# First stage of a graph attention and expert kernel: one statistics pass for two norms, transposes a projection ahead, edge preparation in eight parts

## The chip, the cores and the metric

One core of a Trainium2 chip runs the whole program. The metric is the device time of one execution in microseconds (us); the figure of a kernel is the median of its runs. All arrays are float32 unless said.

## What is computed

The reference is a graph attention layer followed by a mixture-of-experts layer, over 6250 nodes of width 256 and 100000 edges sorted by destination. What matters here is its beginning, the projections that attention later gathers from:

```
x0 = layernorm(x)                         # no gain; kept, it is h0 below
xn = layernorm(x0) * ln1_g + ln1_b        # the layer's own first norm
q, k, v = xn @ Wq + bq, xn @ Wk + bk, xn @ Wv + bv
scores  = <q[dst], k[src] + ef @ We + be> * scale * edge_weight
attn    = segment_softmax(scores by dst);  out = segment_sum(attn * v[src])
x1 = x0 + alpha * (out @ Wo + bo);  ... feed-forward, x + the layer, then the experts
```

Both norms use eps = 1e-5. The variance of `x0` is var / (var + eps), so the second norm of `x` can also be written from the first one's mean and variance: (x - mean) / sqrt(var * (1 + eps) + eps * eps).

## The kernel before

Nodes go in 49 tiles of 128 rows, four tiles to a group: groups 0 to 11 have four tiles, group 12 has one. The first stage takes `x` to `h0_rows` (the first norm), `q_rows` and `kv_rows` in HBM. The edge stage (102 chunks of 1024 edges) gathers from them, and the node and expert stages follow. The order on every engine is written out by hand with semaphores, and each engine runs its instructions in the order written. The first stage runs so:

- SP (DMA queue) loads `x` of group 0 into the single buffer `xb`, nine projection loads (`proj_ld`: Wq, Wv, Wk, the biases, `be`, ln1) and 15 constants. Then, group by group, it stores `h0` of group g+1 (`h0_out`, L486), loads `x` of group g+2 (`x_tiles`, L453), and stores q and k/v of the four tiles of group g (`qkv_out`, L492 and L493). Each issue waits for its semaphore, so what is written behind `h0_out` is not issued ahead of it.
- DVE (VectorE) runs per turn: `rows_normed(g+1)` (statistics L1233, L1236, L1238 of `xb`; wait for the power; four `tensor_scalar` L1243 that write `h0`), `add_bias` (L1282) of tiles 0 and 1 of group g, `first_norm(g+1)` (the same statistics of `h0`, the power again, four `tensor_scalar` that write `xn`), `add_bias` of tiles 2 and 3.
- `add_bias` reads the projection from PSUM and writes one of two buffers `qkv[:, t % 2]`, so it waits until the stores of the tile two before it have landed (`qkv_stored[t % 2]`).
- POOL (GpSimd) computes (var + eps) ** -0.5 for a group, L694, twice a turn.
- PE (TensorE) transposes the four tiles of `xn` (L965), waits for ACT's copy of them to the one buffer `xT` (L799), then does four projections of 768 columns (L990) into two PSUM places; a projection waits for the `add_bias` of the tile two before it.
- ACT (ScalarE) first issues 19 DMAs (edge indices and weights, We, and zeroed rows), then the copies.
- Between group 0 and the loop, DVE prepares the edges in one piece, L1307 to L1351: casts, the packed edge rows `pk`, the windows and the path flag. ACT then stores `pk` to `epack` and the 16-bit destinations to `dst16` (L804, L805).
- The weights `wqkv` are scaled in place by ln1_g after the shift (ln1_b @ W, L974) has been formed from the unscaled ones; all of this comes ahead of the first transposes.
- The edge stage starts when the last q, k and v rows and the packed edges have landed.

Of the kernel before, what the change touches and what calls it, by code (L numbers as in the profile page):

```python
# [20 lines left out]
GROUPS = TILES // GT  # L21
GC = FF // P
# [57 lines left out]
def gnn_moe_program(nc, x, src, dst, ef, ew, Wq, bq, Wk, bk, Wv, bv, We, be, Wo, bo, g1, b1n, g2, b2n,  # L80
# [13 lines left out]
    with ExitStack() as ctx:  # L94
# [34 lines left out]
        half = sb("half", [P, GT])  # L129
# [5 lines left out]
        ve = sb("ve", [P, GT])  # L135
        rs = sb("rs", [P, GT])
# [18 lines left out]
        shift_cols = xT[:, :, 0:P]  # L155
# [55 lines left out]
        hot_e = [hots[:, (2 + u) * EC:(3 + u) * EC].rearrange("p (j n) -> p j n", j=CH) for u in range(2)]  # L211
        attn_T, x1_T, x3_T = (across_of(hots, j) for j in range(3))
# [79 lines left out]
        shift_ps = sem("shift_ps")  # L292
        pool_const = sem("pool_const")
# [156 lines left out]
        def _(sp):  # L450
# [56 lines left out]
            h0_out(GROUPS, 1)
            qkv_out(GROUPS - 1, GT)
# [157 lines left out]
        def _(pool):  # L666
# [33 lines left out]
            rstd(2 * GROUPS, 1)  # L700
            rstd(2 * GROUPS + 1, 1)
# [37 lines left out]
            power = 2 * (GROUPS + 1)  # L739
# [35 lines left out]
        def _(act):  # L775

            act.wait_ge(pool_const, 10)
            for d_t, s_t in ((src_i, src), (dst_i, dst), (ews, ew)):
                v = flat(s_t[0:(P - 1) * RUN], P - 1)
                act.dma_start(d_t[0:A_SPLIT, :], v[0:A_SPLIT, :]).then_inc(edge_ld, 16)  # L780
                act.dma_start(d_t[A_SPLIT:P - 1, :], v[A_SPLIT:P - 1, :]).then_inc(edge_ld, 16)
                act.dma_start(d_t[P - 1:P, 0:TAIL], flat(s_t[(P - 1) * RUN:E], 1)).then_inc(edge_ld, 16)
# [14 lines left out]
            def qkv_group(g, nt):  # L797
                act.wait_ge(xT_ps, g + 1)
                nc.scalar.copy(xT[:, :, 0:nt * P].rearrange("p k (t n) -> p t k n", n=P),  # L799
                               bank(0, 2)[:, 0:nt * 2 * P].rearrange("p (t k n) -> p t k n", k=2, n=P)).then_inc(xT_ready, 1)  # L800

            qkv_group(0, GT)
            act.wait_ge(pack_ready, 1)
            act.dma_start(epack[:, :].rearrange("(p r) f -> p r f", p=P), pk).then_inc(pack_stored, 16)  # L804
            act.dma_start(dst16[:].rearrange("(p r) -> p r", p=P), d16).then_inc(pack_stored, 16)  # L805
            with act.Fori(1, GROUPS) as g:
                qkv_group(g, GT)
            qkv_group(GROUPS, 1)
# [152 lines left out]
        def _(pe):  # L961
# [8 lines left out]

            pe.wait_ge(shift_ready, 1)
            for c0, c1 in ((0, 512), (512, 3 * D)):
                for k in range(2):
                    last = nc.tensor.matmul(ps[:, 2 * 512 + c0:2 * 512 + c1], shift_cols[:, k, :], wqkv[:, k, c0:c1], start=k == 0, stop=k == 1)  # L974
            last.then_inc(shift_ps, 1)


            def qkv_group(g, nt):
                pe.wait_ge(xn_ready, g + 1)
                transposes(xn, nt, 0).then_inc(xT_ps, 1)  # L980
                pe.wait_ge(xT_ready, g + 1)
                for t in range(nt):
                    n = g * GT + t
                    if not (isinstance(g, int) and g == 0 and t < 2):

                        pe.wait_ge(qkv_ready, n - 1)
                    o_ = (2 + 2 * (t % 2)) * 512
                    for c0, c1 in ((0, 512), (512, 3 * D)):
                        for k in range(2):
                            last = nc.tensor.matmul(ps[:, o_ + c0:o_ + c1], xT[:, k, t * P:(t + 1) * P], wqkv[:, k, c0:c1],  # L990
                                                    start=k == 0, stop=k == 1)
                    last.then_inc(qkv_ps, 1)

            qkv_group(0, GT)

            pe.wait_ge(first_ready, 1)
            nc.tensor.matmul(bank(6)[:, 0:NCH], ones[0:NCH, :], first_diag[:, :], start=True, stop=True)
            for f in range(3):
                last = nc.tensor.matmul(bank(7)[0:1, f * P:f * P + NCH], first[:, f:f + 1], ident[0:NCH, 0:NCH], start=True, stop=True)
            last.then_inc(first_ps, 1)  # L1000

            with pe.Fori(1, GROUPS) as g:
                qkv_group(g, GT)
            qkv_group(GROUPS, 1)
# [218 lines left out]
        def _(dve):  # L1223
# [6 lines left out]
            def norm(src_t, nt):  # L1230

                for t in range(nt):
                    step(nc.vector.bn_stats(st[:, t, :], src_t[:, t, :]))  # L1233
# [4 lines left out]
                norms.step(nc.vector.tensor_scalar(ve[:, 0:nt], mv[:, 0:nt, 1], EPS, None, ALU.add))  # L1238
                dve.wait_ge(rstd_ready, norms.base + norms.n)

            def scale_rows(dst_t, src_t, nt, signal=None):
                for t in range(nt):
                    ins = nc.vector.tensor_scalar(dst_t[:, t, :], src_t[:, t, :], mv[:, t, 0:1], rs[:, t:t + 1], ALU.subtract, ALU.mult)  # L1243
                    if signal and t == nt - 1:
                        ins.then_inc(signal, 1)
                    else:
                        step(ins)
                steps.wait()

            def affine(t_, nt, ln, signal=None):  # L1250
                link(nc.vector.tensor_tensor(t_[:, 0:nt, :], t_[:, 0:nt, :], ln[:, 0:1, :].to_broadcast([P, nt, D]), ALU.mult))
                ins = nc.vector.tensor_tensor(t_[:, 0:nt, :], t_[:, 0:nt, :], ln[:, 1:2, :].to_broadcast([P, nt, D]), ALU.add)
                if signal:
                    ins.then_inc(signal, 1)
                else:
                    link(ins)


            def rows_normed(g, nt):
                dve.wait_ge(x_ld, 16 * (g + 1))  # L1260
                norm(xb, nt)
                if not (isinstance(g, int) and g == 0):
                    dve.wait_ge(h0_stored, 16 * g)
                scale_rows(h0, xb, nt, h0_ready)

            def first_norm(g, nt):

                dve.wait_ge(h0_ready, g + 1)
                norm(h0, nt)
                if not (isinstance(g, int) and g == 0):  # L1270
                    dve.wait_ge(xT_ps, g)
                scale_rows(xn, h0, nt, xn_ready)

            def add_bias(g, tiles):
                for t in tiles:
                    n = g * GT + t
                    dve.wait_ge(qkv_ps, n + 1)
                    if not (isinstance(g, int) and g == 0 and t < 2):

                        dve.wait_ge(qkv_stored[t % 2], 2 * 16 * (g * (GT // 2) + t // 2))  # L1280
                    o_ = (2 + 2 * (t % 2)) * 512
                    nc.vector.tensor_tensor(qkv[:, t % 2, :], ps[:, o_:o_ + 3 * D], bqkv[:, :], ALU.add).then_inc(qkv_ready, 1)  # L1282
# [11 lines left out]
            step(nc.vector.tensor_tensor(bqkv[:, :], ps[:, 2 * 512:2 * 512 + 3 * D], bqkv[:, :], ALU.add))  # L1294
            for k in range(2):
                step(nc.vector.tensor_scalar(wqkv[:, k, :], wqkv[:, k, :], ln1[:, 0, k:k + 1], None, ALU.mult))
            steps.wait()
            first_norm(0, GT)
            rows_normed(1, GT)
            add_bias(0, (0, 1))  # L1300
            first_norm(1, GT)
            add_bias(0, (2, 3))


            dve.wait_ge(pool_const, 10)
            dve.wait_ge(edge_ld, 16 * N_EDGE)
            step(nc.vector.tensor_copy(dwin[:, :], dwin_i[:, :]))  # L1307
            step(nc.vector.tensor_copy(dstf, dst_i))
            step(nc.vector.tensor_copy(dprev, dprev_i))
            step(nc.vector.memset(pk[:, :, 6:8], 0.0))  # L1310
# [487 lines left out]
```

## Time and profile before

| | us |
|---|---|
| median of 3 runs (2429.93 to 2432.61) | 2431.56 |
| the profiled execution | 2430.44 |
| its span, first to last instruction | 2428.7 |
| busy PE, DVE, ACT, POOL over the span | 2033.7, 1750.9, 1112.9, 1152.9 |
| end of the last `add_bias` of the first stage | 208.7 |
| first gather of the edge stage | 216.0 |

The profile is of one execution. Busy times overlap between engines; a stage's time is what its slowest chain of waits takes. The first stage is 9% of the span, and only it is edited. A DMA row shows the issue on its queue, not the transfer.

### The profile page before, as it was taken

To read this page: it belongs to the slowest core of one execution; us is meant where nothing else is said; L and a number is where in the kernel's file an instruction comes from. 1 tells how busy PE (TensorE), PEld (TensorE's weight loads), DVE (VectorE), ACT (ScalarE), POOL (GpSimd) and SP (SyncE) were. 2 spreads that over 40 slices of the span, in tenths; PEclk is the share of its full clock that TensorE was granted. 3 is DMA by queue.
4 is the path that set the end of the run, shared out by engine and by line. 5 is a ranking of instruction groups with operands and counts; after the bars stand their busy time and mean duration, and the time that the engine had idled before them with its cause. 6 is when DMAs were issued, how large, how long until landed. Compare 5 with 4: busy or idle time off the path is not lost.

```text
span 2428.7 us, 35725 instructions
## 1 busy us (share of the span) xinstructions
PE 2033.7 (84%) x9433; PEld 1633.4 (67%) x9433; DVE 1750.9 (72%) x3142; ACT 1112.9 (46%) x2116; POOL 1152.9 (47%) x1126
## 2 busy tenths in 40 slices
PE   4886888888888888888888659999999749999994
PEld 2554667777777777677767536666666638888884
DVE  5774999999999999999999725555555534444442
ACT  0002677777767777777777412222222113333331
POOL 1113776666666666666766001222222324444442
PEclk7998899999999999999999869999999969999997
DMA  6665888888888888888888252222222134444445
GB/s 193 215 204 204 280 283 263 251 264 259 257 267 252 267 263 256 263 252 258 263 259 268 69 180 66 79 79 79 80 79 66 42 99 72 70 71 79 71 71 141
DMA packets 243603, 427.18 MB, mean 176 GB/s; under 512 B 45167, under 2 KB 151560, under 8 KB 243129
## 3 DMA queue, kind: packets, MB, share of 16 engines
q0 software_dynamic: 86496, 241.66, 34.9%
q1 hardware_dynamic: 148696, 169.81, 22.2%
q10 hardware_dynamic: 8321, 14.63, 1.8%
q8 instruction: 41, 0.67, 0.1%
q14 instruction: 49, 0.40, 0.1%
HBM read 346.04 MB, written 86.34 MB: 178 GB/s over the span
## 4 chain that ended last, share of the span: by engine, by line
PE 46%; DVE 30%; issue 16%; POOL 2%; ACT 2%; DMA 1%; ACTq 1%; DVEq 0%; SPq 0%; POOLq 0%
PE ps L1199 8%; PE ps L1209 8%; PE ps L1066 8%; PE ps L1171 7%; DVE arena L1461 7%; PE ps L1146 7%; DVE S L1465 7%; DVE arena L1500 5%; DVE arena L1452 5%; PE ps L1156 2%; ACT hots L927 2%; DVE Mm L1493 2%; PE ps L965 1%; PE ps L1164 1%; PE ps L1189 1%
## 5 line engine op out<-in xcount | busy, mean ns | idle before, releaser
L734 POOL DMA_INDIRECT arena<-kv_rows,epk x816 | 786.1, 963 | 360.0 <-issue 241.9
L1099 PE MATMUL ps<-arena,hots 128*128 128x264 f32 x1632 | 422.8, 417 | 111.1 <-issue 105.6
L1099 PEld LDWEIGHTS ps<-arena,hots 128*128 128x128 f32 x1632 | 327.8, 206 | 182.9 <-issue 124.2
L1066 PE MATMUL ps<-q_win,hots 128*128 128x256 f32 x1632 | 393.7, 396 | 0.0
L1066 PEld LDWEIGHTS ps<-q_win,hots 128*128 128x128 f32 x1632 | 314.4, 198 | 49.1 <-issue 3.5
L770 POOL DMA_INDIRECT sum_rows<-arena,to_node x112 | 193.9, 1731 | 254.0 <-DVE arena L1758 202.7
L694 POOL TENSOR_TENSOR rs<-ve,half 128x3 f32<-128x3 f32 (+2 forms) x60 | 54.1, 901 | 546.3 <-DVE ve L1573 379.5
L868 ACT ACTIVATE far_e<-iota,negrel 128x128 bf16<-128x128 f32 x816 | 248.8, 390 | 0.0
L1452 DVE TENSOR_TENSOR arena<-arena,ps 128x2048 f32<-128x2048 f32 x102 | 232.1, 2275 | 22.4 <-DMA arena<-kv_rows,epk 19.9
L1461 DVE TENSOR_TENSOR arena<-arena,ps 128x1024 f32<-128x1024 f32 x204 | 240.2, 1215 | 6.1 <-PE ps L1066 6.1
L1465 DVE TENSOR_REDUCE S<-arena 128x64 f32<-128x2048 f32 x102 | 233.0, 2284 | 1.8
L1500 DVE TENSOR_TENSOR arena<-arena,ps 128x2048 f32<-128x2048 f32 x102 | 232.4, 2279 | 0.3 <-ACT ps L876 0.3
L955 ACT ACTIVATE arena<-ps,b_st 128x256 f32<-128x256 f32 x224 | 106.0, 473 | 272.3 <-PE ps L1199 272.3
L861 ACT ACTIVATE hots<-far_n,ones 128x1024 f32<-128x1024 bf16 x102 | 222.3, 2179 | 3.9
L1199 PE MATMUL ps<-arena,hots 128*128 128x256 f32 x896 | 205.4, 383 | 1.3 <-ACT arena L947 1.3
L1209 PE MATMUL ps<-hots,arena 128*128 128x256 f32 x896 | 202.5, 379 | 0.0
L1199 PEld LDWEIGHTS ps<-arena,hots 128*128 128x128 f32 x896 | 171.9, 192 | 25.8 <-ACT arena L947 2.0
L1146 PE MATMUL ps<-hots,w 128*128 128x384 f32 (+1 forms) x544 | 176.4, 482 | 14.7 <-ACT hots L927 14.7
L927 ACT COPY hots<-ps 128x768 f32<-128x768 f32 (+1 forms) x51 | 39.4, 773 | 325.4 <-PE ps L965 299.1
L1209 PEld LDWEIGHTS ps<-hots,arena 128*128 128x128 f32 x896 | 166.0, 190 | 20.3
L1171 PE MATMUL ps<-w,arena 128*128 128x256 f32 x784 | 178.6, 389 | 0.0
L1754 DVE TENSOR_TENSOR arena<-ps,arena 128x512 f32<-128x512 f32 x56 | 38.7, 692 | 189.1 <-PE ps L1209 189.1
(212 smaller groups left out, 2732.5 us busy)
## 6 DMA issues: line engine op xcount, KB each, us to landing
efb<-in_edge_attr SPq DMA_DIRECT2D x102, 256.0 KB, 4.5
dst_row<-dst SPq DMA_DIRECT2D x102, 256.0 KB, 4.6
arena<-xs_rows SPq DMA_DIRECT2D x56, 260.0 KB, 3.3
acc_rows<-osb SPq DMA_DIRECT2D x102, 132.0 KB
arena<-kv_rows,epk POOLq DMA_INDIRECT x816, 4.4
q_win<-q_rows SPq DMA_DIRECT2D x102, 128.0 KB
kv_rows<-early SPq DMA_DIRECT2D x49, 256.0 KB, 2.3
arena<-in_L_ffn_W ACTq DMA_DIRECT2D x16, 512.0 KB, 10.3
```

The costliest lines, as they stand in the source:

```text
L734: pool.indirect_dma_start(kv[2 * r + u][:, j, :], None, kv_rows[:, :], bass.IndirectOffsetOnAxis(ap=epk[:, r, u, j, 0:1].bitcast(i32), axi ...
L868: ins = nc.scalar.activation(far_e[:, j * P:(j + 1) * P], iota[:, :], ACT.Abs, bias=negrel[:, r, u, j:j + 1])
L1066: last = nc.tensor.matmul(bank(Q_BANK + 2 * n, 2)[:, j * D:(j + 1) * D], hot_n[u][:, n * (CH // 2) + j, :], q_win[:, u, :], start=True, st ...
L1099: last = nc.tensor.matmul(bank(SEG_BANK)[:, 0:ACC], hot_e[u][:, j, :], kv[2 * r + u][:, j, 0:ACC], start=j == 0, stop=j == CH - 1)
L1146: last = nc.tensor.matmul(bank(4 + c % 2)[:, 0:n * P], w1[:, k, c * P:(c + 1) * P], x1_T[:, k, 0:n * P], start=k == 0, stop=k == 1)
L1171: last = nc.tensor.matmul(bank(6, 2)[:, t * D:(t + 1) * D], hid_nd[:, c, t * P:(t + 1) * P], w2[:, c, :], start=c == 0, stop=c == GC - 1)
L1199: last = nc.tensor.matmul(bank(c)[:, 0:MT], m1_st[i % 2][:, k, c * P:(c + 1) * P], xs_T[i % 2][:, k, :], start=k == 0, stop=k == 1)
L1209: last = nc.tensor.matmul(bank(5 + i % 2)[:, t * D:(t + 1) * D], hid[i % 2][:, c, t * P:(t + 1) * P], m2_st[i % 2][:, c, :], start=c == 0, ...
L1452: nc.vector.tensor_tensor(keys, keys, bank(EP_BANK)[:, u * CH * DH:(u + 1) * CH * DH].rearrange("p (j d) -> p j d", j=CH).unsqueeze(2) .to ...
L1461: nc.vector.tensor_tensor(keys, keys, bank(Q_BANK + 2 * n, 2).rearrange("p (j n) -> p j n", j=CH // 2), ALU.mult).then_inc(q_used, 1)
L1465: pairs.step(nc.vector.tensor_reduce(S[:, r, u * CH * H:(u + 1) * CH * H].rearrange("p (h j) -> p j h", h=H), kv[2 * r + u][:, :, D:2 * D] ...
L1500: nc.vector.tensor_tensor(values, values, weight_ps[:, u, :, :].unsqueeze(3).to_broadcast([P, CH, H, DH]), ALU.mult).then_inc(pv_done, 1)
```

## The change

- The statistics are taken once, of `xb`. From them DVE forms two columns, var + eps and var * (1 + eps) + eps * eps, and POOL raises both (8 values a row for a full group) in one instruction. `rows_normed` writes `xn` from `xb` first, then `h0` from `xb`. `first_norm` is gone.
- DVE's turn is now: statistics of group g+1, `add_bias` of tile 0, `rows_normed(g+1)`, `add_bias` of tiles 1, 2, 3, then one part of the edge preparation (turns 1 to 8).
- The transposes of group g+1 stand on PE ahead of the last projection of group g, and ACT copies them to one of two buffers `xT_st`.
- The scaled weights `w_in` have a place of their own, so projection 0 goes ahead of the shift, and the shift matmuls behind it.
- ACT waits for `shift_ready` before it issues its 19 DMAs. The stores to `epack` and `dst16` stand behind the copy of group 10 (`PACKED`).
- The loops are written out turn by turn. SP's order is unchanged.

```diff
 # SP
+            for g in range(GROUPS + 1):
+                h0_out(g, group_tiles(g))
+                if g < GROUPS:
+                    x_tiles(xb, g + 1, group_tiles(g + 1), x_ld)
+                if g >= 1:
+                    qkv_out(g - 1, GT)
...
 # POOL
-            with pool.Fori(0, GROUPS) as g:
-                rstd(2 * g, GT)
-                rstd(2 * g + 1, GT)
+            for g in range(GROUPS + 1):
+                rstd(g, 2 * group_tiles(g))
...
 # ACT
             act.wait_ge(pool_const, 10)
+            act.wait_ge(shift_ready, 1)
...
+            for g in range(GROUPS + 1):
+                rows_across(g)
+                if g == PACKED:
+                    act.wait_ge(pack_ready, 1)
+                    act.dma_start(epack[:, :].rearrange("(p r) f -> p r f", p=P), pk).then_inc(pack_stored, 16)
+                    act.dma_start(dst16[:].rearrange("(p r) -> p r", p=P), d16).then_inc(pack_stored, 16)
...
 # PE
+            rows_across(0)
+            pe.wait_ge(w_scaled, 1)
+            projections(0, 0)
             pe.wait_ge(shift_ready, 1)
...
+            for g in range(GROUPS):
+                for t in range(1 if g == 0 else 0, GT - 1):
+                    projections(g, t)
+                rows_across(g + 1)
+                projections(g, GT - 1)
+                if g == FIRSTS:
+                    pe.wait_ge(first_ready, 1)
...
 # DVE
+            def rows_normed(g):
+                nt = group_tiles(g)
                 dve.wait_ge(rstd_ready, norms.base + norms.n)
+                if g >= 1:
+                    dve.wait_ge(xT_ps, g)
                 for t in range(nt):
+                    ins = nc.vector.tensor_scalar(xn[:, t, :], xb[:, t, :], mv[:, t, 0:1], rs[:, nt + t:nt + t + 1], ALU.subtract, ALU.mult)
+                ins.then_inc(xn_ready, 1)
+                if g >= 1:
                     dve.wait_ge(h0_stored, 16 * g)
+                for t in range(nt):
+                    ins = nc.vector.tensor_scalar(h0[:, t, :], xb[:, t, :], mv[:, t, 0:1], rs[:, t:t + 1], ALU.subtract, ALU.mult)
+                ins.then_inc(h0_ready, 1)
                 dve.wait_ge(h0_ready, g + 1)
...
+            def add_bias(g, t):
+                n = g * GT + t
+                dve.wait_ge(qkv_ps, n + 1)
+                if n >= 2:
+                    dve.wait_ge(qkv_stored[t % 2], 2 * 16 * (g * (GT // 2) + t // 2))
...
+            for g in range(GROUPS):
+                rows_stats(g + 1)
+                add_bias(g, 0)
+                rows_normed(g + 1)
+                for t in range(1, GT):
+                    add_bias(g, t)
+                edge_setup(g)
+            add_bias(GROUPS, 0)
```

## Rows read from the trace of the kernel before

**Rows 1.** Windows: each engine's busy us (instructions), granted clock, DMA share, GB/s.

```profile
90.00:106.00 16.00, 14.43 (x50) 8.51 (x49) 12.31 (x35) 1.01 (x1) 2.01 (x2) 1.00 0.56 186
```

**Rows 2.** Timeline of one turn: start us, us, engine, line, operation.

```profile
112.45 1.40 DVE L1233 BATCH_NORM_STATS2 st<-norms 128x6 f32<-128x256 f32 x4
...
114.61 1.01 POOL L694 TENSOR_TENSOR rs<-ve,half 128x4 f32<-128x4 f32 x1 [5.46 <-DVE ve L1238]
115.75 1.38 DVE L1243 TENSOR_SCALAR norms<-norms,mv,rs 128x256 f32<-128x256 f32 x4 [1.22 <-POOL rs L694]
...
117.32 0.38 SPq L486 DMA_DIRECT2D h_rows<-norms  x1
...
123.87 1.09 PE L965 MATMUL ps<-ident,norms 128*128 128x128 f32 x8 [0.39 <-DVE norms L1243]
123.88 1.97 DVE L1282 TENSOR_TENSOR early<-ps,early 128x768 f32<-128x768 f32 x2
...
125.77 1.40 DVE L1233 BATCH_NORM_STATS2 st<-norms 128x6 f32<-128x256 f32 x4
126.14 10.66 PE L990 MATMUL ps<-early,norms 128*128 128x512 f32 x32 [1.18 <-ACT norms L799]
```

**Rows 3.** POOL's powers by shape, first 212 us: busy us, mean ns.

```profile
L694 POOL TENSOR_TENSOR rs<-ve,half 128x4 f32<-128x4 f32 x24 | 24.2, 1009 | 159.5 <-DVE ve L1238 159.5
L694 POOL TENSOR_TENSOR rs<-ve,half 128x1 f32<-128x1 f32 x2 | 1.1, 549 | 7.3 <-DVE ve L1238 7.3
```

**Rows 4.** Timeline: h0 of a turn, and the add that waited for stores.

```profile
142.44 1.38 DVE L1243 TENSOR_SCALAR norms<-norms,mv,rs 128x256 f32<-128x256 f32 x4 [1.22 <-POOL rs L694]
...
150.72 2.02 DVE L1282 TENSOR_TENSOR early<-ps,early 128x768 f32<-128x768 f32 x2 [0.41 <-DMA kv_rows<-early]
```

**Rows 5.** Windows, as Rows 1: the transfers behind Rows 2's h0 store.

```profile
118.00:120.50 2.50, 2.50 (x9) 1.44 (x8) 2.14 (x6) 0.00 (x0) 0.00 (x0) 1.00 0.87 239
120.50:122.50 2.00, 2.00 (x7) 0.99 (x6) 0.74 (x7) 0.00 (x0) 1.01 (x1) 1.00 0.93 282
122.50:124.50 2.00, 1.61 (x11) 1.16 (x10) 1.93 (x5) 0.00 (x0) 0.00 (x0) 1.00 0.90 338
```

**Rows 6.** Timeline of the start, up to the first projections.

```profile
4.15 0.40 ACTq L780 DMA_DIRECT2D arena<-in_src  x1
...
13.62 0.29 DVE L1288 TENSOR_SCALAR norms<-ones,ln 128x128 f32<-128x128 f32 x1 [3.64 <-DMA beb<-in_L_gnn_be]
...
19.25 1.28 ACT L799 ACT_TABLE_LOAD   x1 [19.25 <-issue]
...
28.47 13.43 PE L990 MATMUL ps<-early,norms 128*128 128x512 f32 x32 [1.10 <-ACT norms L799]
```

**Rows 7.** Timeline: edge preparation's first row, and the statistics right behind it.

```profile
43.89 0.17 DVE L1307 CAST dwin<-dwin_i 102x35 f32<-102x35 int32 x1
...
58.62 1.40 DVE L1233 BATCH_NORM_STATS2 st<-norms 128x6 f32<-128x256 f32 x4 [0.23 <-DVE slow_i L1351]
```

**Rows 8.** Timeline of the queues: store of epack, next store of h0.

```profile
56.13 0.34 ACTq L804 DMA_DIRECT2D epack<-arena  x1
...
63.51 0.40 SPq L486 DMA_DIRECT2D h_rows<-norms  x1
```

**Rows 9.** DMA queues, 62.0 to 64.2 us: packets, MB, share of 16 engines.

```profile
q10 hardware_dynamic: 32, 0.80, 87.4%
```

**Rows 10.** DMA issues, first 60 us: KB each, median us to landing.

```profile
epack<-arena ACTq DMA_DIRECT2D x1, 3136.0 KB, 8.9
```

**Rows 11.** Timeline: the last add of the first stage.

```profile
207.76 0.96 DVE L1282 TENSOR_TENSOR early<-ps,early 128x768 f32<-128x768 f32 x1 [2.57 <-PE ps L990]
```

**Rows 12.** Windows, as Rows 1: three neighbouring stretches of the edge stage.

```profile
259.50:262.90 3.40, 0.91 (x7) 0.56 (x5) 3.40 (x3) 3.37 (x9) 2.49 (x4) 1.00 0.80 231
...
262.90:266.40 3.50, 3.45 (x8) 2.76 (x9) 3.50 (x2) 3.39 (x3) 2.59 (x4) 0.51 0.98 320
266.40:270.00 3.60, 3.60 (x24) 3.24 (x24) 3.56 (x4) 0.64 (x2) 2.73 (x3) 1.00 0.91 290
```

More of the change, by code:

```diff
@@ L21 @@
 GROUPS = TILES // GT
+FIRSTS, PACKED = 5, 10
 GC = FF // P
@@ L128, in gnn_moe_program @@
         fold_b1 = sb("fold_b1", [P, GC])
-        half = sb("half", [P, GT])
+        half = sb("half", [P, 2 * GT])
         ebase = sb("ebase", [P, GT])
@@ L737, in _ @@
                 pair_slots(pool, slot)
-            power = 2 * (GROUPS + 1)
+            power = GROUPS + 1
             def scatter(g):
@@ L969, in _, with rows_across, projections @@
             pe.wait_ge(pool_steps, 9)
+            def rows_across(g):
+                pe.wait_ge(xn_ready, g + 1)
+                if g >= 1:
+                    pe.wait_ge(xT_ready, g)
+                transposes(xn, group_tiles(g), 0).then_inc(xT_ps, 1)
+            def projections(g, t):
+                n = g * GT + t
+                pe.wait_ge(xT_ready, g + 1)
+                if n >= 2:
+                    pe.wait_ge(qkv_ready, n - 1)
+                o_ = (2 + 2 * (t % 2)) * 512
+                for c0, c1 in ((0, 512), (512, 3 * D)):
+                    for k in range(2):
+                        last = nc.tensor.matmul(ps[:, o_ + c0:o_ + c1], xT_st[g % 2][:, k, t * P:(t + 1) * P], w_in[:, k, c0:c1],
+                                                start=k == 0, stop=k == 1)
+                last.then_inc(qkv_ps, 1)
+            rows_across(0)
+            pe.wait_ge(w_scaled, 1)
+            projections(0, 0)
             pe.wait_ge(shift_ready, 1)
@@ L973, in _ @@
                 for k in range(2):
-                    last = nc.tensor.matmul(ps[:, 2 * 512 + c0:2 * 512 + c1], shift_cols[:, k, :], wqkv[:, k, c0:c1], start=k == 0, stop=k == 1)
+                    last = nc.tensor.matmul(ps[:, 6 * 512 + c0:6 * 512 + c1], shift_cols[:, k, :], wqkv[:, k, c0:c1], start=k == 0, stop=k == 1)
             last.then_inc(shift_ps, 1)
[L978 to L1004, printed above, removed]
+            for g in range(GROUPS):
[5 more added lines that the diff above has]
+                    pe.wait_ge(first_ready, 1)
+                    nc.tensor.matmul(bank(6)[:, 0:NCH], ones[0:NCH, :], first_diag[:, :], start=True, stop=True)
+                    for f in range(3):
+                        last = nc.tensor.matmul(bank(7)[0:1, f * P:f * P + NCH], first[:, f:f + 1], ident[0:NCH, 0:NCH], start=True, stop=True)
+                    last.then_inc(first_ps, 1)
+            projections(GROUPS, 0)
             pe.wait_ge(const_ld, 16 * N_CONST)
@@ L1237, in norm @@
                 steps.wait()
-                norms.step(nc.vector.tensor_scalar(ve[:, 0:nt], mv[:, 0:nt, 1], EPS, None, ALU.add))
+                step(nc.vector.tensor_scalar(ve[:, 0:nt], mv[:, 0:nt, 1], EPS, None, ALU.add))
+                steps.wait()
+                norms.step(nc.vector.tensor_scalar(ve[:, nt:2 * nt], mv[:, 0:nt, 1], 1.0 + EPS, EPS * EPS, ALU.mult, ALU.add))
+            def rows_normed(g):
+                nt = group_tiles(g)
                 dve.wait_ge(rstd_ready, norms.base + norms.n)
-            def scale_rows(dst_t, src_t, nt, signal=None):
+                if g >= 1:
+                    dve.wait_ge(xT_ps, g)
@@ L1242, in scale_rows @@
                 for t in range(nt):
[L1243 to L1256, printed above, removed]
@@ L1268, in first_norm @@
+                ins.then_inc(h0_ready, 1)
                 dve.wait_ge(h0_ready, g + 1)
[L1269 to L1282, printed above, removed]
@@ L1287, in _ @@
+            rows_stats(0)
             dve.wait_ge(proj_ld, 16 * N_PROJ)
+            for k in range(2):
+                ins = nc.vector.tensor_scalar(w_in[:, k, :], wqkv[:, k, :], ln1[:, 0, k:k + 1], None, ALU.mult)
+            ins.then_inc(w_scaled, 1)
+            rows_normed(0)
             step(nc.vector.tensor_scalar(shift_cols[:, 0, :], ones[:, :], ln1[:, 1, 0:1], None, ALU.mult))
@@ L1293, in _ @@
             dve.wait_ge(shift_ps, 1)
[L1294 to L1310, printed above, removed]
-            step(nc.vector.tensor_copy(pk[:, :, 0:1].bitcast(i32), src_i.unsqueeze(2)))
-            step(nc.vector.tensor_copy(pk[:, :, 2], ews))
-            step(nc.vector.tensor_copy(d16, dst_i))
-            steps.wait()
@@ L1315, in _ @@
-            step(nc.vector.tensor_scalar(same[:, :], dwin[:, :], dwin[:, BACK - 1:BACK], None, ALU.is_equal))
-            step(nc.vector.tensor_copy(first[:, 1:2], dwin[:, BACK - 1:BACK]))
-            link(nc.vector.tensor_scalar(first_diag[:, :], ident[0:NCH, 0:NCH], dwin[:, BACK - 1:BACK], None, ALU.mult))
-            link(nc.vector.tensor_reduce(first[:, 2:3], same[:, :], AX.X, ALU.add))
-            link(nc.vector.tensor_scalar(first[:, 3:4], iota_col[0:NCH, :], float(STEP), 1.0, ALU.mult, ALU.add))
@@ L1333, in _ @@
-            steps.wait()
-            step(nc.vector.tensor_scalar(pk[:, :, 3], pk[:, :, 3], -BIG, None, ALU.mult))
-            nc.vector.tensor_scalar(p8[:, :, 0, 6], p8[:, :, 0, 6], -BIG, None, ALU.mult).then_inc(pack_ready, 1)
-            dve.wait_ge(first_ps, 1)
-            w3 = row[0:1, :].rearrange("o (f c) -> o f c", f=3)
-            step(nc.vector.tensor_copy(windows[:, :, 0:2], bank(6)[:, 0:NCH].rearrange("p (k u) -> p k u", u=2)))
-            step(nc.vector.tensor_scalar(windows[:, :, 2:4], bank(6)[:, 0:NCH].rearrange("p (k u) -> p k u", u=2), iota_col[:, 0:1], -1.0, ALU.add, ALU.mult))
@@ L1354, in _ @@
-            with dve.Fori(1, GROUPS - 1) as g:
-                steps.enter(g - 1, 22)
-                norms.enter(g - 1, 2)
-                rows_normed(g + 1, GT)
-                add_bias(g, (0, 1))
-                first_norm(g + 1, GT)
-                add_bias(g, (2, 3))
-            steps.leave(GROUPS - 2)
-            norms.leave(GROUPS - 2)
-            rows_normed(GROUPS, 1)
-            first_norm(GROUPS, 1)
-            add_bias(GROUPS - 1, range(GT))
-            add_bias(GROUPS, (0,))
+            link(nc.vector.tensor_tensor(bqkv[:, :], ps[:, 6 * 512:6 * 512 + 3 * D], bqkv[:, :], ALU.add))
```

133 lines of the change are left out of this document (72 added, 61 removed).

## The prediction

> **What bounds the kernel now.** I read the page first: the first stage is the only one edited, and it ends with the last `add_bias` at 208.7 us [rows 11]. Everything behind it hangs on the stores of that add: they land, the packed edges are loaded, and the gathers start at 216.0. So the sum is made for the end of that add, and a shift of it moves the whole span one for one. The profiled execution took 2430.4 us, 1.1 under the median of 2431.6, so a result worked out from it stands for the median within 0.1%.
>
> The windows come next. In the steady part PE is busy 14.4 of 16 us at the full 2.4 GHz and DVE 12.3 [rows 1]: neither is idle enough to be ignored, so the turn has to be read in order of time. The timeline of one turn [rows 2] shows it. Statistics start at 112.45 and again at 125.77: a turn is 13.3 us. `h0` is complete at 115.75 + 1.38 = 117.13, which is 4.68 after the statistics; then 8.64 us pass to the next statistics. PE does four projections in 10.66 (2.66 each), 1.09 of transposes, and waits 1.18 for ACT's copy and 0.39 for `xn`.
>
> The waits of the stretch show one thing more, and it decides this case. The add of tile 2 needs the stores of tile 0 of its group. SP issues those behind the store of the next group's `h0` and the load of the next `x`. In the turn shown, the add starts 6.75 us after `h0` is complete (123.88 against 117.13) [rows 2]; in another the row says that it waited for the k/v store, and it starts 150.72 - 143.82 = 6.90 after [rows 4]. The bytes say the same: 2.5 x 239 + 2 x 282 = 1162 KB moved from 118.0 to 122.5, a little more than the 1049 KB of `h0` and `x` together, and tile 0's 393 KB at 338 GB/s ends at about 123.4, 6.3 after [rows 5]. Today these 6.3 to 6.9 us are filled with two adds and the whole of `first_norm`, which ends just when the stores do. It costs nothing only because that cover is there.
>
> **The change, part by part.**
>
> *A turn.* The way to a complete `h0` grows from 4.68 us. The second variance column adds about 0.2. The power takes 8 values a row: 4 take 1.009 and 1 takes 0.549 [rows 3], so 0.153 a value, 1.62 for 8, which is 0.61 more; between none more and twice the present time (+1.0) I take the slope. The add of tile 0 lies beside the power. Four `tensor_scalar` take 1.38 with a single one at 0.41, so they start 0.32 apart, and `xn`, now written first, puts 1.29 ahead of `h0`. Sum: 4.68 + 0.20 + 0.61 + 1.29 = 6.78.
>
> From there SP does what it did: `h0` store, `x` load, tiles 0 and 1. DVE has only the add of tile 1 (1 us) to do, then sits still: the add of tile 2 cannot start before the stores of tile 0 land, 6.5 us after `h0` (6.1 to 6.9 from the rows above; 6.1 is what is left if the first bytes come as promptly as in rows 5). Two adds and the step to the next statistics take 125.77 - 123.88 = 1.9. The turn becomes 6.78 + 6.5 + 1.9 = 15.2 us, against 13.3. The saved statistics were in the shadow of the stores; the later `h0` is not in anything's shadow.
>
> PE has 4 x 2.66 + 1.09 = 11.7 us of work in it, so the hidden copy is worth nothing; it was worth 1.18 a turn only if PE set the turn. PE now has a gap from the end of projection 3 (about 10.6 after the statistics) to the add of tile 2 (14.2), 3.6 us. In the edge stage a stretch with PE busy 0.91 of 3.4 us is followed by one at 0.51 of the clock, the lower level of 1.2 GHz, and that by a full one [rows 12]. One such dip costs the first projection some 1.5 us, which lands under the power; I add nothing, and 0.5 a turn as the bound.
>
> *Edge preparation.* It took 43.89 to 58.62, 14.7 us in one piece [rows 7]; eight parts with their own waits make it 15.2. Each part stands behind the add of tile 3 and ahead of the statistics in DVE's order, while the idle DVE time is ahead of the add of tile 2. Nothing covers it: 15.2 us are added whole. If it slid into the idle time it would cost 0; the order forbids that.
>
> *The start.* Without ACT's loads the last projection load lands earlier than 13.6 [rows 6]; I take 10. Scaling both weights 1.1, `xn` 1.3, `h0` 1.4, shift columns 0.6: `shift_ready` at 14.4. Only now ACT issues its 19 DMAs, which took from 4.15 to 19.25, 15.1 us [rows 6]; a part of this was waiting on busy queues, so I take 13.5. Table load 1.28 and copy 1.01 follow: projection 0 starts at about 30.3 (28.5 before [rows 6]); bounds 27 and 34. At the lower clock a tile takes twice 2.66. So 5.3, then the shift matmuls, about 3.1 and half of it at the lower clock, and the bias add 1.0: the statistics of group 1, which DVE has behind the shift, start at 39.9 (bounds 36 and 43.5).
>
> *The store of `epack`.* It moves 3136 KB in 8.9 us [rows 10]. While it ran, its queue alone had packets (32, 0.80 MB, from 62.0 to 64.2) [rows 9], and it was issued while SP had nothing to send: SP's next store was issued at 63.51, 7.4 us behind it [rows 8]. After the change it is issued with the copy of group 10, in the middle of a turn, just as that turn's `x` load starts to move. The stores of tile 0 then come later by what is left of 8 us: 7, bounds 0 (the queues share without loss) and 9. The Trainium skill, "DMA: Bandwidth & Descriptors", section on queues, rings and completion order, says that an engine goes round its queues a packet at a time and drains several descriptors of one before it switches. By it, as an estimate, SP would get through in some 3 to 4 us, and the sum would be 3 to 4 less; the row with one queue alone speaks for the longer wait.
>
> *The tail.* In the last turn, from the statistics of group 12, PE finishes tile 0 of group 11 (1.7), does three tiles, two transposes and tile 48 (4 x 2.66 + 0.3), and the add follows (0.2 + 0.96): 13.9.
>
> *Sum.* 39.9 + 11 turns x 15.2 (167.2) + 15.2 + 7 + 13.9 = 243.2, against 208.7: 34.5 later. 2430.4 + 34.5 = 2465 us, slower by 1.4%.
>
> **The rivals.**
>
> *The stores of tile 0 do not gate (the other side).* Speaks for it: they have landed in 6.3 us, and little of the wait is seen today. Then the turn goes by the load of `x`, done 5.2 us after `h0` (bytes above, 122.3 against 117.1): 6.78 + 5.2 = 12.0, and in turns with a part of the preparation by DVE's own work. This is 6.78 to `h0`, add 1.0, projection 3 2.66 and its wait 0.2, add 1.0: 11.65 plus the part. End: 39.9 + 12.0 + 8 x 11.65 + 15.2 + 2 x 12.0 + 7 + 13.9 = 205.2, 3.5 earlier: 2427, within 0.2%; and with `epack` hidden too, 2420, faster. It decides where a turn is under 11.9 us, that is where the stores land 3.2 us after `h0`. Against it: SP's order is unchanged, and 4 us of queue stand ahead of tile 0. Chances 0.06 (same) and 0.05 (faster).
>
> *The store of `epack` is hidden.* The same as the forecast less 7: 2458. It lies in the range; it is within the forecast's 0.80.
>
> *POOL and DVE do not work side by side.* The add of tile 0 now lies beside the power. If one waits for the other, each turn has 0.9 more: 2475, also within the forecast's 0.80.
>
> *The clock stays down.* If the gap kept PE at the lower level, a turn would be 4 x 5.3 + 2.2 = 23.4, and eleven turns some 90 us more: about 2550. Against it: PE works at full clock again one stretch after the dip [rows 12]. 0.03.
>
> *Half of the gate.* If tile 0's stores land early in part (5 us), the turn is 13.7 and the end 226.7: 2448. 0.06.
>
> **How the numbers follow.** The likeliest case holds 0.80: a turn of 14.8 to 15.7 moves the sum by -4 and +6, the start by 4 each way, `epack` by -7 and +2, the power and the clock by up to 10 up. With the half gate: 2443 to 2484. Differences under 0.2% (5 us) cannot be told from no change. Faster 0.05, same 0.06, slower 0.89.
>
> **What would show each step.** The turns without preparation (the first and the last two, of which one has the `epack` store) at 15.2 us; DVE idle about 5 us ahead of the add of tile 2, released by the k/v store; no wait of PE for ACT's copy, but one of 3 to 4 us for the add; a power of 1.6 us; ACT's copy of group 0 at about 29; one turn longer by 7 where `epack` is issued; the last add at about 243; the edge stage and all behind it as long as before. The forecast is wrong if the add of tile 2 follows that of tile 1 at once, or if a part of the preparation costs less than its own length.

## The result, and the profile after

The changed kernel takes 2473.1 us (median of 4 runs, 2472.7 to 2474.3) against 2431.3 for the kernel before (4 runs): a ratio of 1.0173, 95% interval 1.0155 to 1.0191, slower by 42 us. The forecast was 2465 us, slower by 34.5.

All of it lies in the first stage. These are its last add and the first gather in the changed kernel, beside [rows 11] and the table of the kernel before. Columns: start us, us, engine, line, operation; in brackets, how long the engine had stood idle just before and what ended that wait.

```profile
250.55 0.96 DVE L1265 TENSOR_TENSOR early<-ps,early 128x768 f32<-128x768 f32 x1 [1.62 <-PE ps L982]
...
258.69 1.20 POOL L730 DMA_INDIRECT arena<-kv_rows,epk  x1 [20.67 <-DMA epk<-epack]
```

The last add ends at 251.5 against 208.7, the first gather starts at 258.7 against 216.0, both 42.7 to 42.8 later. From the first gather to the end it is 2212.7 us before and 2212.8 after, so all behind the first stage takes as long as it did.

One whole turn of the changed kernel, with part 5 of the edge preparation at its head, to be laid beside [rows 2]:

```profile
144.14 1.57 DVE L1296 TENSOR_TENSOR arena<-arena 128x784 f32<-128x784 f32 x1
...
145.74 1.41 DVE L1235 BATCH_NORM_STATS2 st<-norms 128x6 f32<-128x256 f32 x4
...
147.95 0.96 DVE L1265 TENSOR_TENSOR early<-ps,early 128x768 f32<-128x768 f32 x1
148.12 1.64 POOL L693 TENSOR_TENSOR rs<-ve,half 128x8 f32<-128x8 f32 x1 [15.25 <-DVE ve L1242]
149.79 1.38 DVE L1250 TENSOR_SCALAR norms<-norms,mv,rs 128x256 f32<-128x256 f32 x4 [0.89 <-POOL rs L693]
151.09 1.38 DVE L1255 TENSOR_SCALAR norms<-norms,mv,rs 128x256 f32<-128x256 f32 x4
152.50 0.37 SPq L493 DMA_DIRECT2D h_rows<-norms  x1
152.50 0.96 DVE L1265 TENSOR_TENSOR early<-ps,early 128x768 f32<-128x768 f32 x1
...
152.91 0.51 SPq L460 DMA_DIRECT2D norms<-in_x  x1
153.46 1.04 SPq L499 DMA_DIRECT2D q_rows<-early  x1
...
154.55 0.50 SPq L500 DMA_DIRECT2D kv_rows<-early  x1
...
159.14 1.88 DVE L1265 TENSOR_TENSOR early<-ps,early 128x768 f32<-128x768 f32 x2 [5.68 <-DMA kv_rows<-early]
...
160.24 1.10 PE L982 MATMUL ps<-hots 128*128 128x512 f32 x2 [3.74 <-DVE early L1265]
```

Read it from the statistics at 145.74. `h0` is complete at 151.09 + 1.38 = 152.47, 6.73 later (4.68 before, [rows 2]). SP then issues the `h0` store, the `x` load, and only behind them tile 0's q and k/v, at 153.46 and 154.55, although tile 0's add was over at 148.91. DVE adds tile 1 and sits still for 5.68 us; the row names the k/v store as what ended the wait. The adds of tiles 2 and 3 start at 159.14, 6.67 after `h0`: within the 6.1 to 6.9 of the forecast. PE waited 3.74 us for that add in its turn.

The waits of a longer stretch say how often (us in total, times, longest). The first two lines are of the changed kernel, 56 to 245 us; the last is of the kernel before, 70 to 190 us, which is nine turns.

```profile
DVE early L1265 <- DMA kv_rows<-early: 71.1, 12, 13.3
PE ps L982 <- DVE early L1265: 51.4, 16, 11.5
...
DVE early L1282 <- DMA kv_rows<-early: 1.6, 3, 0.6
```

### The profile page after: what moved, and what is told of

Its sections match the earlier page's. It is cut to its first block, busy times and chain, and to the rows that moved or that the text cites. A ratio compares the mean times of both kernels' runs of the same rounds, so it can differ in the third digit from the quotient of the medians.

```text
span 2471.5 us, 35107 instructions
## 1 busy us (share of the span) xinstructions
PE 2040.7 (83%) x9433; PEld 1637.9 (66%) x9433; DVE 1731.1 (70%) x3044; ACT 1113.9 (45%) x2116; POOL 1146.2 (46%) x1113
## 4 chain that ended last, share of the span: by engine, by line
PE 47%; DVE 32%; issue 9%; DMA 4%; ACT 2%; POOL 2%; ACTq 2%; SPq 1%; DVEq 1%; POOLq 0%
PE ps L1200 8%; PE ps L1210 8%; PE ps L1067 7%; PE ps L1172 7%; DVE arena L1436 7%; PE ps L1147 7%; DVE S L1440 7%; DVE arena L1475 5%; DVE arena L1427 5%; PE ps L982 2%; DMA kv_rows<-early 2%; PE ps L1157 2%; ACT hots L924 2%; DVE Mm L1468 1%; PE ps L962 1%
## 5 line engine op out<-in xcount | busy, mean ns | idle before, releaser
L693 POOL TENSOR_TENSOR rs<-ve,half 128x3 f32<-128x3 f32 (+3 forms) x47 | 49.2, 1047 | 590.7 <-DVE ve L1548 378.4
```

## The experiments

Each was timed beside the kernel before, 4 to 10 runs of each; the changed kernel's own runs are those above. "First gather" is from the one profiled run of each kernel. It is the sharper gauge of the first stage, because the rest of the span was between 2212.3 and 2216.4 us in them for no reason that I found.

| kernel | median us | to before, 95% interval | first gather us |
|---|---|---|---|
| before | 2431 to 2434 | 1 | 216.0 |
| changed | 2473.1 | 1.0173 (1.0155 to 1.0191) | 258.7 |
| before_one_pass | 2429.4 | 0.999 (0.998 to 0.9999) | 214.6 |
| setup_in_gap | 2460.0 | 1.012 (1.0102 to 1.0139) | 243.5 |
| h0_first | 2460.7 | 1.0118 (1.0101 to 1.0135) | 245.7 |
| tile0_first | 2460.3 | 1.011 (1.0094 to 1.0127) | 244.8 |
| four_buffers | 2434.2 | 1.001 (1.000 to 1.002) | 217.7 |
| epack_split | 2469.9 | 1.0155 (1.0138 to 1.0172) | 253.2 |
| copy_first | 2465.2 | 1.0133 (1.0116 to 1.015) | 248.5 |
| four_two_x | 2419.1 | 0.994 (0.9924 to 0.9957) | 202.3 |
| four_two_x_copy_first | 2411.1 | 0.9907 (0.9891 to 0.9924) | 193.1 |
| x1_early | 2403.1 | 0.987 (0.9854 to 0.9886) | 186.3 |
| epack_spread | 2398.9 | 0.9857 (0.984 to 0.9873) | 180.6 |
| x1_early_epack_spread | 2394.9 | 0.9838 (0.9822 to 0.9855) | 181.0 |

**Was the second statistics pass ever on the path?** (before_one_pass)

```diff
 # first_norm of the kernel before; POOL raises once a group
                 dve.wait_ge(h0_ready, g + 1)
-                norm(h0, nt)
```

> The kernel before with its second statistics pass and second power left out (xn is scaled with the numbers of the first pass, so q, k and v differ from the reference's). Theory: the pass lay in the shadow of the stores of tile 0, which land 6.1 to 6.9 us after h0 is complete, so the turn stays at 4.7 + 6.5 + 1.9 = 13.1 us against 13.3, and the time within 5 us of 2431. Rival, the pass was on the path of DVE: its 3.3 us (1.5 + 0.4 + 0.3 and 1.1 of waiting for the power) are saved in each of 12 turns, down to about 2392 or to where PE's 12.9 us a turn stop it, 2427.

The time is 0.1% less. A turn from its profile:

```profile
104.40 5.43 PE L988 MATMUL ps<-early,norms 128*128 128x512 f32 x16 [0.41 <-DVE early L1279]
105.13 1.37 DVE L1241 TENSOR_SCALAR norms<-norms,mv,rs 128x256 f32<-128x256 f32 x4
...
110.21 2.01 DVE L1279 TENSOR_TENSOR early<-ps,early 128x768 f32<-128x768 f32 x2 [3.71 <-DMA kv_rows<-early]
...
112.14 1.39 DVE L1231 BATCH_NORM_STATS2 st<-norms 128x6 f32<-128x256 f32 x4
...
125.53 1.40 DVE L1231 BATCH_NORM_STATS2 st<-norms 128x6 f32<-128x256 f32 x4
```

What the pass took is now a wait of 3.71 us for the k/v store, and the turn is 13.4 us (13.3 with the pass, [rows 2]). So the pass cost nothing, and the point on which the forecast was built is shown on the old kernel. The time by itself does not tell this from the rival's other end, 2427, where PE's own 12.9 us a turn would be the limit: 2429.4 lies between. The trace does. The turn is 13.4 and not 12.9, and PE waits for DVE in it (0.41 us in the row). By these numbers PE is only some 0.5 us a turn behind the stores, so the old kernel had no more than that to gain a turn even without their wait.

**Do the parts of the preparation cost their length only where they lie?** (setup_in_gap)

```diff
-                for t in range(1, GT):
-                    add_bias(g, t)
-                edge_setup(g)
+                add_bias(g, 1)
+                edge_setup(g)
+                add_bias(g, 2)
+                add_bias(g, 3)
```

> The changed kernel with each part of the edge preparation moved from behind the add of tile 3 to ahead of the add of tile 2. Theory: DVE sits still there for 5.6 us waiting for the stores, each part is 1.2 to 3.2 us, so all 15.3 us are hidden: 2473 - 15 = 2458, and turns of 15.2 us. Rival, the wait is not of fixed length from h0 (it follows DVE's or PE's own pace): the parts still cost their length, 2473.

The first gather comes 15.2 us earlier, all that the parts are long; the median is 13.1 less. A turn with part 7 (1.2 us) ran from 149.79 to 165.62 and the next, with part 8, to 180.89:

```profile
149.79 1.40 DVE L1235 BATCH_NORM_STATS2 st<-norms 128x6 f32<-128x256 f32 x4
153.64 0.96 DVE L1265 TENSOR_TENSOR early<-ps,early 128x768 f32<-128x768 f32 x1 [1.57 <-PE ps L982]
...
163.79 1.90 DVE L1265 TENSOR_TENSOR early<-ps,early 128x768 f32<-128x768 f32 x2 [4.47 <-DMA kv_rows<-early]
165.62 1.39 DVE L1235 BATCH_NORM_STATS2 st<-norms 128x6 f32<-128x256 f32 x4
...
179.10 1.87 DVE L1265 TENSOR_TENSOR early<-ps,early 128x768 f32<-128x768 f32 x2 [3.50 <-DMA kv_rows<-early]
180.89 1.39 DVE L1235 BATCH_NORM_STATS2 st<-norms 128x6 f32<-128x256 f32 x4
```

What is left of the wait is 4.47 and 3.50: the part has used the rest.

**Is the wait counted from `h0`?** (h0_first: the two loops of `rows_normed` change places, and the load of `x` waits for `xn_ready`)

> The changed kernel with h0 written ahead of xn, and the load of x waiting for xn. Theory: the stores of tile 0 are counted from h0, so the turn is 1.3 us shorter where the load of x comes no later, less up to 0.5 for its later issue: 0.8 to 1.3 us in each of 11 turns, 2459 to 2464. Rival, the turn is counted from xn (the transposes and PE) or from x: the same or slower, 2473 to 2480.

```profile
89.90 1.41 DVE L1236 BATCH_NORM_STATS2 st<-norms 128x6 f32<-128x256 f32 x4
...
93.94 1.38 DVE L1251 TENSOR_SCALAR norms<-norms,mv,rs 128x256 f32<-128x256 f32 x4 [0.88 <-POOL rs L694]
...
101.92 1.92 DVE L1266 TENSOR_TENSOR early<-ps,early 128x768 f32<-128x768 f32 x2 [4.31 <-DMA kv_rows<-early]
```

2460.7, and the first gather 13.0 us earlier, 1.2 a turn: the upper half of what was expected. In the turn shown `h0` is complete at 93.94 + 1.38 = 95.32, 5.42 after the statistics in place of 6.73, and the add of tile 2 starts 6.60 after that, much as in the changed kernel (6.67). The wait follows `h0`.

**What in SP's order makes it?** (tile0_first)

```diff
             for g in range(GROUPS + 1):
+                if g >= 1:
+                    qkv_out(g - 1, 1)
                 h0_out(g, group_tiles(g))
...
                 if g >= 1:
-                    qkv_out(g - 1, GT)
+                    qkv_out(g - 1, GT, 1)
```

> The changed kernel with one thing altered: SP issues the stores of tile 0 ahead of the store of h0 and the load of x, and those of tiles 1 to 3 behind them. Theory: the add of tile 2 goes at once; the add of tile 3 then waits for the stores of tile 1, now the first behind x, which land about 6.3 us after h0 (h0 and x 5.2, 393 KB at 338 GB/s 1.2). The turn is 6.8 + 6.3 + 1.0 = 14.1 against 15.15, 11 turns save 11 to 12: 2461 to 2462, with the wait for k/v ahead of the add of tile 3 in place of tile 2. Rival, the wait is not for what stands ahead in SP's order: no change, 2473; or it goes altogether: 12.0 us a turn, 2435.

2460.3, and the first gather 13.9 us earlier. The last rows of a turn:

```profile
161.97 1.37 DVE L1257 TENSOR_SCALAR norms<-norms,mv,rs 128x256 f32<-128x256 f32 x4
163.38 0.96 DVE L1267 TENSOR_TENSOR early<-ps,early 128x768 f32<-128x768 f32 x1
...
164.49 0.96 DVE L1267 TENSOR_TENSOR early<-ps,early 128x768 f32<-128x768 f32 x1 [0.15 <-PE ps L984]
...
169.93 0.96 DVE L1267 TENSOR_TENSOR early<-ps,early 128x768 f32<-128x768 f32 x1 [4.48 <-DMA kv_rows<-early]
```

`h0` is complete at 161.97 + 1.37 = 163.34. The add of tile 2 (164.49) follows that of tile 1 almost at once, and the wait stands ahead of tile 3's, 169.93 - 163.34 = 6.6 after `h0` (6.3 expected). The edit changes nothing but the order of SP's issues and moves the wait from one tile to the next: it is what stands ahead in SP's order that makes the wait.

**And without the wait?** (four_buffers)

```diff
-        qkv = early[:, 6 * D:12 * D].rearrange("p (r n) -> p r n", r=2)
+        qkv = [early[:, o:o + 3 * D] for o in (6 * D, 9 * D, 0, 3 * D)]
...
-                if n >= 2:
-                    dve.wait_ge(qkv_stored[t % 2], 2 * 16 * (g * (GT // 2) + t // 2))
+                if g >= 1:
+                    dve.wait_ge(qkv_stored[t], 2 * 16 * g)
```

> The changed kernel with four buffers for q, k and v (the two new ones where the unscaled weights lay) and a semaphore for each, so that an add waits for the stores of the tile four before it. Theory: the 5.6 us wait goes, the turn goes by the load of x or DVE's own work: 12.0 without a part of the preparation, 11.7 and the part with one. From 42.5 at the first turn: 2 x 12.0 + 8 x 11.7 + 15.3 + 12.0 + 7.7 for epack + 15.3 gives 210 for the last add against 251.5, about 2432. Rival, the wait of the add has another cause (the queue's pace as a whole): a wait of the same length turns up at the load of x or at the next add, and the time stays above 2460.

2434.2, and the last add ends at 210.6 (210 expected). Two buffers more give back 41 of the 42.7 us at the first gather. The load of `x` is next, as expected (0.61 us in the first turn), and where `epack` is stored the statistics now wait 8.32 us for it:

```profile
55.43 1.41 DVE L1235 BATCH_NORM_STATS2 st<-norms 128x6 f32<-128x256 f32 x4 [0.61 <-DMA norms<-in_x]
...
184.36 1.40 DVE L1235 BATCH_NORM_STATS2 st<-norms 128x6 f32<-128x256 f32 x4 [8.32 <-DMA norms<-in_x]
```

**The store of `epack`.** (epack_split)

```diff
-                    act.dma_start(epack[:, :].rearrange("(p r) f -> p r f", p=P), pk).then_inc(pack_stored, 16)
+                    e3 = epack[:, :].rearrange("(p r) f -> p r f", p=P)
+                    for r0 in range(0, RUN, RUN // 14):
+                        act.dma_start(e3[:, r0:r0 + RUN // 14, :], pk[:, r0:r0 + RUN // 14, :]).then_inc(pack_stored, 16)
```

> The changed kernel with the store of epack issued as 14 stores of 56 edges a partition (1792 bytes a piece in place of 25088), at the same place. In the changed kernel this turn is 22.9 us long against 15.1, a stall of 7.7. Theory: a DMA engine takes the queues' pieces one by one, so each of SP's 48 small pieces an engine (x, q and k/v of tile 0) waits for one of ACT's; at 1792 bytes that is about 0.08 us each, and the stall is about 4 us. Rival, ACT's queue is served until it is empty, or the bytes as such take the time (3.3 MB at 400 GB/s, 8 us): the stall stays at 7 to 8. By the time of the whole kernel 2469 against 2473.

In the changed kernel the two queues moved this between 206 and 212 us (packets, MB, share of 16 engines), with the wait that it left behind:

```profile
DMA packets 206, 2.65 MB, mean 442 GB/s; under 512 B 16, under 2 KB 104, under 8 KB 104
...
q10 hardware_dynamic: 102, 2.56, 101.4%
q1 hardware_dynamic: 104, 0.09, 4.4%
...
217.87 1.92 DVE L1265 TENSOR_TENSOR early<-ps,early 128x768 f32<-128x768 f32 x2 [13.32 <-DMA kv_rows<-early]
```

In this stretch 102 pieces of ACT's queue (q10) and 104 of SP's (q1) moved: one for one, though ACT's are 25088 bytes and SP's at most 2 KB, 16 of them under 512 bytes. With pieces of 1792 bytes the wait ahead of tile 2 is 6.46 and the turn 17.6 us in place of 22.9:

```profile
210.94 0.96 DVE L1267 TENSOR_TENSOR early<-ps,early 128x768 f32<-128x768 f32 x1 [6.46 <-DMA kv_rows<-early]
```

The stall is 2.4 us, less than the 4 expected, and not the rival's 7 to 8. It is part of this that ACT's issues took 12.9 us for the 14 and so thinned the queue; how much of the gain is that and how much the size was not separated. So this run alone does not exclude that ACT's queue is served until it is empty; the count of pieces above does.

**The start.** (copy_first: ACT's copy of group 0 stands ahead of its 19 DMAs and the waits in front of them)

> The changed kernel with ACT's copy of group 0 ahead of its 19 DMAs. Theory: in the changed kernel these issues, 16.2 to 31.2 us, hold the copy and with it projection 0 (33.6) and the statistics of group 1 (42.5). With the copy first projection 0 starts at about 18, and the statistics of group 1 at 27 to 30, as soon as x has landed: 12 to 15 us less, 2458 to 2461. Rival, the load of x or of the edges takes over: the first turns wait for DMA and the time stays within 5 us of 2473.

```profile
24.78 0.96 DVE L1333 TENSOR_TENSOR early<-ps,early 128x768 f32<-128x768 f32 x1 [8.48 <-PE ps L992]
...
31.58 1.41 DVE L1235 BATCH_NORM_STATS2 st<-norms 128x6 f32<-128x256 f32 x4 [5.84 <-DMA norms<-in_x]
```

The bias that DVE's adds need is ready at 25.7 in place of 42.5, but the statistics then wait 5.84 us for `x` and start at 31.6. 10.2 us are gained at the first gather, 8 in the median: less than the 12 to 15 expected, since the rival's wait for `x` took a part of it.

**Towards a version that beats both.** four_two_x adds to four_buffers a second `x` buffer in free space of `hots`, so that each load is issued a turn earlier, and puts the parts between the adds of tiles 2 and 3, where DVE waits for PE. The next adds copy_first to it, x1_early issues group 1's `x` ahead of the constants, and epack_spread, built on four_two_x_copy_first as x1_early is, deals the 14 pieces out over three turns:

```diff
-                if g == PACKED:
+                if 9 <= g <= 11:
                     act.wait_ge(pack_ready, 1)
+                    for j in range(5 * (g - 9), min(5 * (g - 8), 14)):
+                        r0 = j * 56
+                        act.dma_start(e3[:, r0:r0 + 56, :], pk[:, r0:r0 + 56, :]).then_inc(pack_stored, 16)
```

> The changed kernel with four buffers for q, k and v, two for x (each load issued a turn earlier), and the parts of the edge preparation between the adds of tiles 2 and 3. Theory: the turn goes by DVE's own work and PE at 11.7 us, the parts have 1.7 us of cover each (3 us left of 15.3), and the store of epack finds a turn of slack in both loads and stores: 43.1 + 11 x 11.7 + 3 + 13 gives 188 for the last add, 21 less than the kernel before, about 2411. Rival, the store of epack still stops the turn: 2419. Rival, the queue as a whole is the limit (2.6 MB a turn at 240 GB/s, 11 us) and the wait moves: over 2425.

2419.1 against 2411 expected: the first rival's number. The other turns are 11.6 to 12.6 us, but that behind the store of `epack` is 20.9 (160.95 to 181.87). A turn of slack did not hide it; that the stores had used part of the slack already is likely (at 116.25 an add waited 0.49 us for one) but not shown.

```profile
171.17 0.96 DVE L1270 TENSOR_TENSOR early<-ps,early 128x768 f32<-128x768 f32 x1 [7.94 <-DMA kv_rows<-early]
```

> The kernel of four_two_x with ACT's copy of group 0 ahead of its DMAs. Theory: both gains add, as one is in the start and the other in the turns: 12 to 15 us under four_two_x, about 2398. Rival, the DMAs of the edges now fall into the first turns and take it back: within 4 us of four_two_x.

2411.1, 8.0 less. That is neither the expected 12 to 15 nor the rival's 0 to 4: the gains add, but the gain is the smaller one that copy_first had, and the statistics of group 1 again wait for `x`, 5.1 us.

> four_two_x_copy_first with the load of x of group 1 issued behind the projection loads, ahead of the 15 constants. There the statistics of group 1 waited 5.1 us for it, to 31.2, with DVE free at 26.1. Theory: this wait goes, 4 to 5 us less than that kernel's 2411. Rival, the 0.5 MB delay the projection loads' users or the constants' own users: within 1 us of it.

2403.1, 8.0 less, 6.8 by the first gather, where 4 to 5 was expected. The statistics of group 1 start at 25.72 in place of 31.18, and the projection behind them takes 2.82 us in place of 4.92; part of the latter comes on top.

> four_two_x_copy_first with the store of epack in 14 pieces of 1792 bytes a partition, five behind each of the copies of groups 9 and 10 and four behind that of 11. There one turn near it is 21.6 us long against 11.7, a stall of 9. Theory: pieces go one for one with SP's and a turn has 1.1 MB more to move in 11.7 us, so a turn loses 0 to 2 us: 4 to 8 less than 2411. Rival, the bytes take their time wherever they lie (8 us): within 2 us of 2411.

2398.9, 12.2 less, above the expected 4 to 8. The turn of 21.6 us is 12.2 now (147.93 to 160.12), and the worst wait for a store in the last turns is 1.50 us. That makes 9.4 us. Some 3 us more of this profile's 12.5 at the first gather lie in the start, which the edit does not touch: `x` landed earlier, and the statistics of group 1 waited 2.95 us for it in place of 5.07. How much of the median is of this kind was not found out.

> Both of the last two edits. Theory: one is in the start, the other in the last turns, so the gains add: 2399 to 2403. Rival, one of them takes the other's cover: over 2405.

2394.9 is the best, 1.6% under the kernel before, and it is below the expected range. The theory that the gains add does not hold, though: 8.0 and 12.2 were measured singly, 16.2 together. In its profiled run (2397.6, the slowest of its four) the first gather is no earlier than in epack_spread (181.0 against 180.6). There DVE waited 1.27 us for the store of group 0's `h0` before it could write the next, the adds and the projection behind them came later, and that projection took 4.51 us:

```profile
32.91 1.38 DVE L1264 TENSOR_SCALAR norms<-hots,mv,rs 128x256 f32<-128x256 f32 x4 [1.27 <-DMA h_rows<-norms]
...
35.42 4.51 PE L989 MATMUL ps<-hots,norms 128*128 128x512 f32 x8 [2.24 <-DVE early L1274]
...
39.98 0.96 DVE L1274 TENSOR_TENSOR early<-ps,early 128x768 f32<-128x768 f32 x1 [3.83 <-PE ps L989]
```

## Why the prediction was right, and what was mis-sized

- **The direction and the turn.** The way to `h0` was forecast at 6.78 and took 6.73; from `h0` to the add of tile 2 it was 6.5 and 6.67; a turn without a part 15.2 and 15.1 (42.49 to 57.61). The power of 8 values was 1.62 and 1.64. That the removed pass lay in the stores' shadow is shown by before_one_pass, that the wait is counted from `h0` by h0_first, and that SP's order makes it by tile0_first; four_buffers takes it away. One reading of the rivals was off: by its own bytes the load of `x` is done at 122.1 and not 122.3, 5.0 after `h0`, which makes the turn of that rival 11.8 and not 12.0 and changes nothing.
- **The preparation.** 15.2 forecast, 15.3 by adding up the eight stretches between the adds and the statistics; setup_in_gap shows that it costs by its place.
- **`epack`: the size right, the way to it partly luck.** 7 forecast, 7.7 measured (the turn from 196.83 to 219.71 is 22.88, less 15.15). The forecast leant on a row in which ACT's queue moved alone. In the changed kernel the queues shared, one piece for one, and SP lost almost the whole time all the same: the store (3136 KB in pieces of 25088 bytes) is 128 pieces, 8 for each of the 16 DMA engines, of some 0.95 us each (6 us x 16 x 1.014 / 102), 7.6 us in all, and SP had more than 8 of its own pieces an engine to move until tile 0 was stored (the load of `x` alone is 512 KB in pieces of at most 2 KB). The Trainium skill, "DMA: Bandwidth & Descriptors", section on queues, rings and completion order, has an engine drain several descriptors of one queue before it switches; here the two queues' pieces went one for one, 102 and 104, and the stall was twice what the prediction had worked out from it. That estimate left out that all 8 of ACT's pieces an engine could be among the several drained at once, so it is the count and not the stall that speaks against the rule. The measurement decides.
- **The start: a term that was too small.** The last projection load landed at 11.7, not 10; `shift_ready` came at 16.1, not 14.4; and ACT's issues took 15.0 us, not 13.5. I had taken a discount on the waiting in them, and it came back in one instruction, 4.90 us in the kernel before and 7.00 here:

```profile
21.09 7.00 ACTq L785 DMA_DIRECT2D weblk<-in_L_gnn_We  x1
...
31.19 1.28 ACT L797 ACT_TABLE_LOAD   x1 [31.19 <-issue]
32.48 1.01 ACT L797 COPY norms<-ps 128x1024 f32<-128x1024 f32 x1
33.64 5.17 PE L982 MATMUL ps<-hots,norms 128*128 128x512 f32 x8 [17.41 <-ACT norms L797]
...
42.49 1.41 DVE L1235 BATCH_NORM_STATS2 st<-norms 128x6 f32<-128x256 f32 x4
```

  Projection 0 started at 33.6, 3.3 later than forecast, and what follows it took 8.9 us in place of 9.6. So the statistics of group 1 start at 42.5 against 39.9: 2.6 of the 8.3 us that the last add is later than forecast. The first projection did take twice its time (5.17), as forecast, but the profile has the granted clock at 1.00 there; what slowed it is not shown.
- **The clock: a term that I set to nothing.** After PE had stood idle for 3.7 us, its granted clock was at the lower level (1.2 GHz) for a while. A projection, 2.7 us otherwise, then took 5.5, and the add of tile 0 came out from under the power. The last three lines are windows, as [rows 1]; the clock is the column behind POOL:

```profile
56.92 5.46 PE L982 MATMUL ps<-hots 128*128 128x512 f32 x8 [3.73 <-DVE early L1265]
...
62.42 0.96 DVE L1265 TENSOR_TENSOR early<-ps,early 128x768 f32<-128x768 f32 x1 [2.14 <-PE ps L982]
...
53.20:56.90 3.70, 0.00 (x0) 0.01 (x1) 1.08 (x2) 0.00 (x0) 0.00 (x0) 0.80 0.83 303
56.90:62.40 5.50, 5.48 (x9) 3.08 (x10) 2.94 (x11) 0.00 (x0) 1.64 (x1) 0.51 0.40 145
62.40:67.40 5.00, 5.00 (x17) 2.83 (x17) 4.50 (x10) 0.00 (x0) 0.00 (x0) 1.00 0.10 34
```

  `xn` starts at 63.29, 5.7 after the statistics in place of 4.1: 1.6 lost. In the last full turn the same costs 0.8 (add of tile 0 at 223.68, waited 1.68). In the tail the add of tile 0 waited 2.77 (240.01), and the whole tail took 15.35 us in place of 13.9, 1.5 more. That is some 3.9 us. In the other turns it stayed hidden. This fits the bound given (0.5 a turn, 5.5 in all), not the value taken.
- **The rest.** 2.6 and 3.9 of 8.3 are named, 0.7 is `epack`. The remaining 1.1 is in the stores' landing times: 6.6 to 6.7 after `h0` in most turns, but 7.1, 6.9 and 7.1 in three.

## What to carry to other kernels

Before removing work, look at what ends behind it: the statistics pass ended just when a store landed, and the trace of before said so in a wait of 0.4 us that looked like nothing. In a queue that issues in order, every transfer is as late as the wait ahead of it, so moving one producer moves all that stand behind (`h0` is 2.05 us later here, 6.73 after the statistics in place of 4.68, and 1.3 of it is `xn` being written first). Work meant to fill idle time must stand ahead of the wait that makes the idle time, not behind it.

## What the runs showed of the hardware

- Two DMA queues were served piece for piece although their pieces were of very different size: 2.56 MB against 0.09 MB in the same 6 us. A large store beside a queue of small pieces stalled that queue for 7.7 us. Cut into small pieces and spread over three turns, in the kernel with two `x` buffers, it left turns of 11.8, 11.9 and 12.2 us where there had been one of 21.6.
- POOL's power of 8 values beside DVE's add from PSUM slowed neither: 1.64 us, as the slope of [rows 3] has it, and 0.96, as in the adds with no power beside them.
- One DMA issue can hold its engine for long. The issue of 8 KB of `We` held ACT for 4.9 us in the kernel before, 7.0 in the changed one and 9.1 in the last. The 16 DMA engines were busy throughout the 7.0 (share 1.08); what the issue waits for is not shown.
- The clock does not fall at every gap: PE's granted clock stayed at 1.00 through 3.1 us of idling (71.0 to 74.1 us) and the projection behind it took its usual 2.7 us.
